# Cross-attention and a routed expert layer on one core: another queue for the store of the context's deviations, and another spread of the expert weights' loads

### Which function is being tuned?

```python
x = x + xattn(layernorm_noscale(x), ctx, ...)   # layernorms with gain and bias inside, softmax(q k^T / 16) v, Wo
y = layernorm_noscale(x)
aff = softmax(y @ Wr + br)                      # 31 experts
vals, idx = top_k(aff, 3)
shared = gelu(y @ ws1 + bs1) @ ws2 + bs2
routed = sum over the 3 picked e of aff[e] * (gelu(y @ We1[e] + Be1[e]) @ We2[e] + Be2[e])
out = x + shared + routed + y                   # the expert layer returns shared + routed + its input
```

### What does the change do?

The store of the deviations leaves the SyncE program; ScalarE issues it on its own queue, between its copy of the turned probabilities (and of x, in steps that start a tile) and its further work of the step. GpSimd makes the deviations first and copies them into the last column of the context afterwards. The 42 expert weights (24 of W1, 18 of W2) were issued one W1 a step in steps 1 to 24 and one W2 a step in steps 1 to 18; now they are issued one or two a step in steps 1 to 31, W1 first.

```diff
--- before.py
+++ after.py
@@ -54,6 +54,7 @@
 SLOTS = 4
 XS = 6
 CS = 6
+SPREAD = 31
 
 SPARE = XS * P
 
@@ -313,7 +314,6 @@
         LATE = 21
         STEPS = range(-2, B + 5)
         assert len(STEPS) == 39
-        w1_order, w2_order = list(range(EARLY1)), list(range(EARLY2))
         FILL_STEP, SHIFT_STEP = 24, 20
         EXPERT_DMAS = EARLY1 + EARLY2 + 5
         PADS_SP, PADS_POOL = range(0, 20), range(20, NE)
@@ -362,13 +362,6 @@
                     sp.wait_ge(mix_made, b + 1 - CS)
                     alone(sp)
                 sp.dma_start(c_sb[b % CS][:, :, 0:D2], ctx[b].rearrange("p (t d) -> p t d", d=D2)).then_inc(c_in[b % CS], 16)
-
-            def store_devs(b):
-
-                sp.wait_ge(ctx_dev, b + 1)
-                alone(sp)
-                sp.dma_start(dev_rows[b].rearrange("n (p k) -> p n k", k=3),
-                             st(b - 2)[:, 0:3, 2:4].rearrange("p k n -> p n k")).then_inc(rows_out[b % 4], 16)
 
             def load_turned(b):
 
@@ -405,7 +398,6 @@
 
             def step(i):
                 if batch(i + 1) is not None:
-                    store_devs(i + 1)
                     load_turned(i + 1)
                 if batch(i + 4) is not None:
                     load_ctx(i + 4)
@@ -420,15 +412,16 @@
                 if i == FILL_STEP + 2:
                     sp.dma_start(w1_all[:, NE, :], w1[NE]).then_inc(shared_in, 16)
                     sp.dma_start(w2_all[:, NE, :], w2[NE]).then_inc(shared_in, 16)
-                if 1 <= i <= len(w1_order):
-                    e = w1_order[i - 1]
-                    sp.dma_start(w1_all[:, e, :], w1[e]).then_inc(expert_in, 16)
-                if 1 <= i <= len(w2_order):
-                    e = w2_order[i - 1]
-                    if e == 10:
-                        sp.wait_ge(folds_ready, 2)
-                        alone(sp)
-                    sp.dma_start(w2_all[:, e, :], w2[e]).then_inc(expert_in, 16)
+                if 1 <= i <= SPREAD:
+                    n = EARLY1 + EARLY2
+                    for e in range(n * (i - 1) // SPREAD, n * i // SPREAD):
+                        if e < EARLY1:
+                            sp.dma_start(w1_all[:, e, :], w1[e]).then_inc(expert_in, 16)
+                        else:
+                            if e == EARLY1:
+                                sp.wait_ge(folds_ready, 2)
+                                alone(sp)
+                            sp.dma_start(w2_all[:, e - EARLY1, :], w2[e - EARLY1]).then_inc(expert_in, 16)
             def late1(lo, hi):
                 sp.dma_start(w1_all[:, lo:hi, :], w1[lo:hi].rearrange("e p n -> p e n")).then_inc(expert_in, 16)
 
@@ -563,9 +556,9 @@
                     pool.tensor_tensor(m[:, 4:5, 3], m[:, 4:5, 2], mhalf[:, 4:5], ALU.pow).then_inc(resid_rstd, 1)
                 if b is not None:
                     pool.wait_ge(ctx_rstd, b + 1)
-                    pool.tensor_tensor(c_sb[b % CS][:, :, D2], m[:, 0:3, 2], m[:, 0:3, 3], ALU.mult).then_inc(ctx_last, 1)
-                    pool.wait_ge(ctx_last, b + 1)
                     pool.tensor_tensor(m[:, 0:3, 2], m[:, 0:3, 2], m[:, 0:3, 3], ALU.mult).then_inc(ctx_dev, 1)
+                    pool.wait_ge(ctx_dev, b + 1)
+                    pool.tensor_scalar(c_sb[b % CS][:, :, D2], m[:, 0:3, 2], 1.0, None, ALU.mult).then_inc(ctx_last, 1)
                 t = ends(i - 4)
                 if t is not None and t < TILES - 1:
                     s = t % 2
@@ -648,6 +641,12 @@
                     if t >= 2:
                         act.wait_ge(q_made, t - 1)
                     act.activation(z1t[t % 2], z1_ps, ACT.Copy).then_inc(x_t_copied, 1)
+                b = batch(i + 1)
+                if b is not None:
+                    act.wait_ge(ctx_dev, b + 1)
+                    alone(act)
+                    act.dma_start(dev_rows[b].rearrange("n (p k) -> p n k", k=3),
+                                  st(b - 2)[:, 0:3, 2:4].rearrange("p k n -> p n k")).then_inc(rows_out[b % 4], 16)
                 t = ends(i - 5)
                 if t is not None:
                     s, s4 = t % 2, t % SLOTS
```

### What does the profiler show before the change?

How to read it: one execution, slowest core, us unless ns; L and a number is a source line. 1 busy time by engine, 2 the same in 40 slices (tenths; PEclk the granted TensorE clock), 3 DMA queues, 4 the chain that set the end, 5 groups by cost and what they waited for, 6 DMA issues and landing times.

```text
span 552.0 us, 13237 instructions
## 1 busy us (share of the span) xinstructions
PE 476.4 (86%) x2976; PEld 407.3 (74%) x2976; DVE 357.2 (65%) x1604; ACT 250.3 (45%) x841; POOL 252.3 (46%) x382
## 2 busy tenths in 40 slices
PE   6785877858795978787879999999999999999994
PEld 6564755636663756565658999989999999999993
DVE  5645656746556675664664777767777777775497
ACT  1334432535435364472634665655555555554230
POOL 4322353762646556465460565554444444444000
PEclk9899777978868797997889999999999999999998
DMA  6778798997988889865772666665444444442897
GB/s 193 125 167 183 172 208 202 237 213 159 226 210 192 204 177 193 211 112 119 234 268 71 187 198 197 188 176 159 137 138 138 137 138 138 137 139 87 309 401 253
DMA packets 81102, 101.22 MB, mean 183 GB/s; under 512 B 18049, under 2 KB 63394, under 8 KB 81026
## 3 DMA queue, kind: packets, MB, share of 16 engines
q1 hardware_dynamic: 70818, 74.34, 55.1%
q0 software_dynamic: 9168, 25.49, 12.6%
q10 hardware_dynamic: 1040, 0.55, 0.6%
HBM read 68.63 MB, written 31.71 MB: 182 GB/s over the span
## 4 chain that ended last, share of the span: by engine, by line
PE 45%; DMA 28%; DVE 8%; SPq 7%; issue 6%; POOL 2%; ACT 2%; another core or an unknown queue 1%; DVEq 0%; ACTq 0%; POOLq 0%
DMA dev_rows<-w1b_all 24%; PE bank L1311 17%; PE bank L1322 17%; DVE base L1080 4%; PE bank L1300 4%; SPq L425 2%; PE bank L1226 1%; SPq L388 1%; SPq L431 1%; PE bank L1217 1%; SPq L387 1%; DVE base L1073 1%; DMA w_all<-routed_rows 1%; DMA w_all<-dev_rows 1%; DMA w_all<-in_rows 1%
## 5 line engine op out<-in xcount | busy, mean ns | idle before, releaser
L604 POOL DMA_INDIRECT routed_rows<-tok,token x105 | 101.4, 966 | 112.4 <-issue 58.8
L712 ACT ACTIVATE up<-bank,b_all 128x128 f32<-128x128 f32 x260 | 81.2, 363 | 100.9 <-PE bank L1311 62.1
L1311 PE MATMUL bank<-tok,w1b_all 128*128 128x128 f32 x840 | 111.1, 275 | 0.7 <-DVE w1b_all L1021 0.4
L1322 PE MATMUL bank<-w_all,up 128*128 x420 | 108.2, 380 | 0.0
L1311 PEld LDWEIGHTS bank<-tok,w1b_all 128*128 128x128 f32 x840 | 102.1, 192 | 1.2 <-issue 0.6
L1029 DVE TENSOR_SCALAR tok<-bank,gate,inverse 128x256 f32<-128x256 f32 x105 | 57.1, 544 | 52.1 <-PE bank L1322 26.4
L589 POOL DMA_INDIRECT expert_rows_in<-xt,slot x75 | 74.1, 988 | 28.9 <-issue 26.6
L1322 PEld LDWEIGHTS bank<-w_all,up 128*128 128x128 f32 x420 | 71.8, 191 | 5.6
L1145 PE MATMUL bank<-w_all,tok 128*100 128x361 f32 x64 | 30.9, 569 | 29.3 <-DMA w_all<-dev_rows 25.7
L743 ACT ACTIVATE tok<-bank 128x256 f32<-128x256 f32 x105 | 40.1, 383 | 32.9 <-issue 22.2
L556 POOL TENSOR_TENSOR w1b_all<-w1b_all,eps_cols 128x5 f32<-128x5 f32 (+1 forms) x32 | 8.1, 253 | 96.8 <-DVE w1b_all L875 95.2
(11 more groups left out here) (209 smaller groups left out, 909.7 us busy)
## 6 DMA issues: line engine op xcount, KB each, us to landing
xt<-expert_rows_in SPq DMA_DIRECT2D x105, 133.0 KB
w_all<-in_w SPq DMA_DIRECT2D x44, 256.0 KB, 5.8
w_all<-in_ctx SPq DMA_DIRECT2D x32, 288.0 KB, 6.8
w_all<-in_ctx_t SPq DMA_DIRECT2D x32, 180.5 KB
w_all<-routed_rows SPq DMA_DIRECT2D x5, 1152.0 KB, 11.7
w_all<-dev_rows SPq DMA_DIRECT2D x32, 141.0 KB
base<-in_x SPq DMA_DIRECT2D x25, 128.0 KB, 6.5
w_all<-routed_rows SPq DMA_DIRECT2D x4, 768.0 KB, 14.3
```

Of the source, the lines that this page charges most:

```text
L604: pool.indirect_dma_start(routed_rows, bass.IndirectOffsetOnAxis(ap=token[sx][:, 0:1], axis=0), y_sb[sx], None).then_inc(put[sx], 16)
L712: ins = act.activation(up[s][:, m * P:m * P + P], up_ps[s][:, m * P:m * P + P], ACT.Gelu, bias=b1_all[:, e, m:m + 1].rearrange("p o n -> p ...
L1311: mm = pe.matmul(up_ps[s][:, m * P:m * P + P], w[:, c * INTER + m * P:c * INTER + m * P + P], xtt[s][:, c * P:c * P + P], start=(c == 0), ...
L1322: mm = pe.matmul(down_ps[s], up[s][:, m * P:m * P + P], w, start=(m == 0), stop=(m == 1))
```

### How long did it take before?

| what | value |
|---|---|
| median of 3 runs | 561.93 us |
| the profiled execution's time, its span | 553.62 us, 552.0 us |
| TensorE, VectorE, ScalarE, GpSimd busy | 86%, 65%, 45%, 46% of the span |
| queue q1 (SyncE's) | 74.34 MB, 55.1% of the 16 DMA engines' span |
| chain that ended last | PE 45%, DMA 28%, of it the landing of the store into `dev_rows` 24% |
| SyncE's waits for that landing up to 340 us | 86.0 us in 25 waits |
| a step's loads, KB: context, turned context, x (in a step that starts a tile), deviations read back, one expert matrix | 288.0, 180.5 + 90.2, 128.0, 1.4 + 141.0, 256.0 |
| first and last issue of the store (L370) | 14.3 us, 247.0 us |
| granted TensorE clock, 150 to 180 us and 297 to 500 us | 0.76, 1.00 of full speed |

### What was predicted before the run?

It took first-stage steps with two weights as paced by SyncE and its queue, then by DMA work: 8.55 to 7.4 us in 18 steps, 21 us, minus 3 and 2, 16 us less: 546 us, range 532 to 558.

### Did it help?

Run time went down by 8.1%.

The changed kernel took 517.57 us (median of 10 runs, 509.08 to 521.91), the kernel before beside it 561.86 us (10 runs). The ratio is 0.919, with a 95% interval of 0.909 to 0.928: 44 us less. The profiled execution took 520.62 us and is one of the longer ones of this kernel, while that of before was one of the shorter ones (553.62 us), so their spans differ by 33 us only.

The account below looks back on a forecast made before the run.

Parts of the forecast that it names:

- what replaces it is the DMA engines' own work, 0.89 x 8.55 = 7.6 us a step: First-stage steps loading two expert weights: with the store's wait gone, 89% of the 8.55 us step remains as DMA work.
- The spread's 0.7 us in 18 steps: First stage: spreading the weights takes 165 KB off a step, 0.7 us at 242 GB/s, leaving 6.9 us of DMA work.
- 3 were charged: Last seven steps of the spread: 347 KB more each, 1.4 us of DMA work a step, charged 3 us in all.
- The sum, 21 - 3 - 2: Whole kernel: 21 us gained in 18 steps, less 3 for the last seven steps and 2 for GpSimd, 16 us less.
- The idle 41%: Late first stage: DMA engines 59% busy at 134 GB/s, so idle time takes most of the weights added to the last seven steps.
- program stops until it has landed: First stage, SyncE: it waits for the deviations' store to land before loading them back, 6.71 and 5.56 us of a step.
- GpSimd as the next bound, 2 us charged: First stage: a GpSimd step with a scatter lasts 6.3 us, the next bound just under the DMA one; 2 us charged.
- The strongest way to the other side, 574 us: First stage: loaded-back rows land behind 700 KB, ScalarE blocked on GpSimd delays TensorE 0.4 us in 31 steps; slower 0.09.

### Why was the prediction wrong?

It gave 546 us, range 532 to 558, and faster as the likeliest side; the kernel took 517.57 us. The side and the place were right, the size was not: 16 us forecast, 44 us measured.

**The main cause.** Before, one program, SyncE's, held a loop: store the deviations, wait until they had landed, read them back, issue the step's weights, and only then store the next batch's. Over the 31 intervals between stores, 188.8 us passed from a store to its read-back and 43.9 us from a read-back to the next store, when nothing was waited for but SyncE's own issuing. With ScalarE issuing the store the first sum was 193.7 us and the second 2.0 us. These 42 us, 1.35 us a step, stand in no term of the forecast. The store moved alone, with all weights loaded as before, took 516.28 us beside 558.71 us of the kernel before: it is the whole gain. Putting the store ahead of the weights on the old queue, which cuts the second sum to 29.5 us, took 538.09 us. With ScalarE issuing the store, but only once SyncE had seen the one before it land, it took 517.58 us beside 549.54 us, 32 of the 38.5 us that the store alone gave there: a second store on its way is not where most of the gain comes from.

**The step that failed: "what replaces it is the DMA engines' own work, 0.89 x 8.55 = 7.6 us a step".** The prediction read the 89% DMA share as work that the bytes needed, took 6.9 us of it to be left after the spread, and so forecast a step of 7.4 us, 1.15 us less in 18 steps. With the store moved alone, the same 512 KB of weights a step passed in 6.77 us instead of 8.18 (mean of the 14 intervals from the store of batch 6 to that of batch 20), at 237 GB/s and a share of 0.92 in the window from 60 to 180 us, where before had 202 GB/s at 0.87: 17% more bytes a second for 5 points of share. The share is not proportional to the bytes: divided by it, as the prediction did to get 242 GB/s, the two rows give 232 and 258 GB/s. The Trainium skill, "Perfetto Trace Analysis", section "Identifying the Most-Contended Engine", says that with 16 DMA engines occupancy misleads and that HBM utilization (which goes by the bytes moved) is to be read instead; that the share misleads is what these runs show too. The page of the profile before had a hint: a slice with 268 GB/s between 276 and 290 us, at a share of 0.77. But it moved weights in large pieces and token rows, not the transfers of a step, so it proves no rate for those.

**The spread's 0.7 us in 18 steps.** With the spread alone those 14 intervals went from 8.18 to 7.59 us, near what was forecast, and the last 11 from 6.96 to 7.71 us, 8 us in all where 3 were charged; the kernel took 551.37 us, 1.5% less. Once the store was away from SyncE the spread added nothing measurable: 510.23 us with it, 511.07 us without. The two parts of the change do not add up. Of the 0.59 us that the spread alone took off the 14 intervals, 0.39 us lay between the read-back and the next store, where two steps in three have one issue of a weight fewer; with the store elsewhere, that piece no longer counts. The rest of it, some traffic less, was not told apart.

**The sum, 21 - 3 - 2.** The 18 intervals with two weights fell from 145.5 to 115.5 us: 30 us where the sum has 21 (a step of 6.4 us, not 7.4). The two ahead of them fell from 10.6 to 7.3 us and were left out: the loop held every step, not only those with two weights. The last 11 fell from 76.5 to 72.9 us, 3.6 us gained where 3 were charged. The idle 41% that this charge rests on is of a window from 240 to 270 us, most of it behind the last store; from 207 to 247 us, where the steps in question lie, the share was 0.82 at 174 GB/s. The three groups make 37 us in this pair of executions, whose spans differ by 33 us, while the medians of 10 differ by 44; what makes up the rest is not shown.

**The own queue.** That SyncE's "program stops until it has landed" was read rightly from the chain, but which part of the loop the change removes was not worked out. The landing stayed: 6.5 us from a store to its read-back before, 6.9 us after (medians of the 14 intervals). The Trainium skill, "DMA: Bandwidth & Descriptors", section "Issuing engines are not separate DMA queues", says that transfers of all issuing engines run on the same 16 DMA engines, and that another issuing engine saves only the sequencer's time for the issue, usually small beside the transfer. The traces agree that the landing is no shorter from ScalarE's queue; the saved issue time, 1.35 us a step, was not small, since it stood in a loop of 31 turns.

**GpSimd as the next bound, 2 us charged.** The bound was named rightly: up to the last store of the changed kernel no step of GpSimd with a scatter is shorter than 6.18 us, half of the 18 are 6.18 to 6.28 us, and 13 of the 31 intervals between stores lie between 6.05 and 6.35 us. With the stage's weights taken out of the changed kernel the stores still came 6.19 us apart in the 14 intervals, against 6.67. It was not "just under" another bound of 6.9 us. No run made GpSimd faster, so what it costs is not shown, and it isn't alone: in the chain from 60 to 180 us stood about 21 us of GpSimd and 22 of TensorE, and in a shorter execution of the same kernel (508.31 us) 27 and 58, without any landing. Without the weights the last store came at 198.8 us, against 211.3 and 201.8 us in two executions of the changed kernel: their traffic costs 3 to 12 us, not measured side by side.

**The strongest way to the other side, 574 us** (late rows, and ScalarE blocked on GpSimd). The landing of the read-back rows makes up 4% of the chain, 1% before, and ScalarE did come to wait: 17.4 us from 60 to 180 us ahead of one operation, where before had no such wait. The trace of the changed kernel has it as:

```profile
ACT w_all L658 <- POOL w1b_all L559: 17.4, 10, 2.8
```

Neither brought a loss: even when ScalarE was also made to wait for the landing of the store before, the kernel took 517.58 us beside 549.54 us of before.

### What carries over to other kernels?

When the chain shows one transfer landing in every step, find the loop that it stands in and list what lies between a landing and the next issue of the same transfer: on an engine that issues everything in program order, unrelated issues stand in that loop, and each turn pays for them. A small transfer whose data another engine makes is best issued by an engine that is there at that moment; it lands no sooner, but the loop is cut. Before the DMA share is used as a floor, compare the bytes a second of several windows with their shares: where they don't rise together, as here (0.87 at 202 GB/s, 0.92 at 237, 0.93 at 298), the share is no measure of the work that is left.

### What did the hardware show that was not expected?

- The landing of a 3.0 KB store hardly depended on what was ahead of it in its queue: medians over the 14 intervals from batch 6 to batch 20 of 6.5 us behind 512 KB of weights, 6.65 us ahead of them on the same queue, 6.98 us on another queue. In the ten traces with weights in the stage the median lay between 6.2 and 7.0 us; only with the step's weights gone altogether did it fall, to 5.1 us. That speaks for the load of the DMA engines and against the place in a queue. These are times from issue to read-back, and include a few steps in which SyncE came late for another reason.
- TensorE's granted clock up to the last store was 0.94 of full speed (2.4 GHz) instead of 0.86, with shorter waits, and TensorE's busy time over the span fell from 476.4 to 459.7 us for the same 2,976 products. TensorE did not hold the step before: the chain from 60 to 180 us has nothing of it. The store moved alone had its last store as early as the changed kernel (210.9 and 211.3 us) at a lower clock in the first 200 us (0.91 and 0.94).
